# Decoder layer on eight cores: raw x transposed, K/V weights centred on chip, own query product in one f32 product, half of the query rotation on GpSimd, and new orders on all engines

## The chip, the cores and the metric

One Trainium2 chip, all 8 cores, one launch. The cores share no data: each writes its own 128 of the 1024 rows. The metric is the device time of the slowest core in microseconds (us), median of several executions. In the profile PE is TensorE, DVE is VectorE, ACT is ScalarE, POOL is GpSimd, SP is SyncE.

## The reference

One decoder layer on x of 1024 x 512, f32. Attention has 32 query heads on 8 key/value heads, with 16 numbers a head. The feed-forward part has 1792 hidden units and int32 weights in -128..127 with a scale for each row.

```
x = x + layernorm(attention(layernorm(x)))     # q, k rotated (rope), causal softmax, @ Wo.T
x = x + layernorm(ffn(layernorm(x)))           # silu(gate) * up, then down
layernorm(x) = (x - mean) / sqrt(var + 1e-5)   # over the 512 numbers of a row, no weights
```

## The kernel before

Core c owns the rows c, c+8, c+16, ...: 128 query rows. Keys and values of all 1024 rows are computed on every core, in 8 tiles of 128 rows.

**Exact products.** Products of f32 numbers are made of f32r operands split in two: a high part (a cast, on ACT) and a low part (number minus high part, on DVE or POOL). A product is high x high + high x low + low x high, three f32r products (`product_of_high`, `product_of_low`).

**Stage 1, projections.** `SEQ = [0, 1, 2, 3, 4, OWN, 5, 6, 7]` is the order of the tiles, and a step s stands for a place in it. For a step: DVE takes the statistics of the rows (`LN`, L721; `MEAN`, L725; `VAR`, L729) and subtracts the mean (`XN`, L752), PE transposes the centred tile (`XT`, L973), ACT casts it to `xT_hi` (`XH`, L618), DVE makes `xT_lo` (`XL`, L779), PE multiplies with the split weights (`PJ`, L957), and ACT takes the product out of PSUM and scales it with 1/std (`PO`, L626 to L632), which POOL computes by a power (`LN` in POOL's list, L524). For a key tile, POOL rotates the keys (`KR`, L426 to L429), ACT and DVE split them (`KH`, L643; `KL`, L775), PE transposes them (`KT`) and ACT copies them to `kT` (`KE`, L637). The split of the 512 x 256 K/V weights (L608, L757, L558) and of the 512 x 512 query weights (`WQ`, L612, L761) is made beside it. The own tile goes the same way with the query weights; its rotation `QR` is on DVE in two halves, then `QH`, `QL`, the transpose `QT` and the copies `QE` (L651, L784) into `qT`.

**Stage 2, attention.** For each of the 8 key/value heads g: scores in three parts (`S.g.1` 512+256 columns, `S.g.2` 768, `S.g.3` 1024) go to two pairs of PSUM banks, DVE adds the mask and takes the row maxima in place (L795); `MP` splits the maxima (L801, L803), PE transposes them into a row of `qT` through PSUM (`M`, L1056 and ACT L656), so that the second, transposed score product (`ST.g.b`, b = 0 to 4) comes out with the maximum subtracted; ACT takes its exponential (L664), and PE multiplies with the values, for 4 heads at once (`PV.u.b`). The three banks of `M` and `ST` are used in turn, and a turn waits until ACT has read the turn three before. `B` transposes the sums, DVE divides (L818, L820), `AX` transposes again, and `WO` is the output product into bank 3.

**The flag.** `LOOK` steps read every 128 x 1024 piece of the feed-forward weights on ACT (square and sum, L677) or DVE (square and maximum, L812), to see if the weights are small enough for one f32r product; `MOST`, `TURNED` and `FLAG` reduce this to one number, and PE, DVE and SP branch on it (`LARGE`).

**Stage 3, the second layernorm.** Statistics of `WO`'s product, 1/std on POOL, x2 = product * rstd + x2 (L832), statistics of x2, and x2n = x2 - mean (L840), which PE transposes. The mean of the attention output is put back into x2 later on POOL (`shift`, L590, L597).

**Stage 4, feed-forward** in groups of 512, 512, 512 and 256 hidden units, and the last layernorm. This part isn't changed.

**What sets the order.** `schedule()` builds the four lists `PE_STEPS`, `ACT_STEPS`, `DVE_STEPS` and `POOL_STEPS`, which each engine works off in order, waiting on semaphores. SP issues all loads of x and of the attention weights in one queue without a wait (L473), then wo after the last `XN`. The feed-forward weights are loaded from POOL's queue: `GU.0` to `GU.2` (2 MB each, L531), `GU.3` (1 MB) and `DOWN` (3.5 MB, L579). `WARM.n.b` is n bf16 products on zeros into bank b, for the clock of PE.

Of the kernel before, what the change touches and what calls it, by code (L numbers as in the profile page):

```python
# [48 lines left out]
SEQ = [0, 1, 2, 3, 4, OWN, 5, 6, 7]  # L49
# [34 lines left out]
def schedule():  # L84

    pe, act, dve, pool = [], [], [], []
    last = len(SEQ) - 1
    looks = [("LOOK", k) for k in range(len(LOOKS))]

    def score(g, part):  # L90
        if g < NKV:
            pe.append(("S", g, part))
            dve.append(("S", g, part))

    def tile(s):
        return 0 <= s <= last

    def key(s):
        return tile(s) and SEQ[s] != OWN

    pe.append(("WARM", 9, TURNED[1]))
    dve += [("LN", 0), ("MEAN", 0), ("VAR", 0), ("XN", 0), ("LN", 1), ("WKV", 0), ("MEAN", 1), ("XN", 1), ("VAR", 1), ("XL", 0), ("LN", 2),
            ("XL", 1), ("MEAN", 2), ("XN", 2), ("VAR", 2), ("LN", 3), ("WQ", 0), ("MEAN", 3), ("VAR", 3)]
    act += [("WKV",), ("XH", 0)]
    pool += [("LN", 0), ("WKV", 1), ("LN", 1), ("LN", 2)]
    pe += [("XT", 0), ("WARM", 2, TURNED[1])]
    for r in range(last + 1):
        if tile(r + 1):  # L110
            pe.append(("XT", r + 1))
            act.append(("XH", r + 1))
        if r:
            if tile(r + 1):
                dve.append(("XL", r + 1))
            if tile(r + 2):
                dve.append(("XN", r + 2))
            if tile(r + 3):
                dve.append(("LN", r + 3))
            if r < HT:  # L120
                dve.append(("WQ", r))
            if tile(r + 3):
                dve += [("MEAN", r + 3), ("VAR", r + 3)]
        if r < HT:
            act.append(("WQ", r))
        if r == OWN_AT + 1:
            dve.append(("QR", 0))
        if r == OWN_AT + 2:
            dve.append(("QR", 1))
        pe.append(("PJ", r))  # L130
        if r < last - 1:
            act.append(("PO", r))
        if key(r):
            pool.append(("KR", SEQ[r]))
        if tile(r + 3):
            pool.append(("LN", r + 3))
        if key(r - 2):
            pe.append(("KT", SEQ[r - 2]))
            act.append(("KE", SEQ[r - 2]))
        if key(r - 1) and r < last:  # L140
            act.append(("KH", SEQ[r - 1]))
            dve.append(("KL", SEQ[r - 1]))
        if r == OWN_AT + 2:
            act += [("PO", r), ("QH", 0), ("QH", 1)]
            dve += [("QL", 0), ("QL", 1)]
        if r in (0, 2, 4):
            pool.append(("GU", r // 2))

    pe += [("QT",), ("KT", TT - 2)]
    act.insert(act.index(("QH", 1)), ("PO", last))  # L150
    act.insert(act.index(("KE", TT - 3)), ("QE", *QE_ACT[0]))
    act += [("KH", TT - 2)] + [("QE", *at) for at in QE_ACT[1:3]] + [("KH", TT - 1), ("QE", *QE_ACT[3]), ("KE", TT - 2), ("KE", TT - 1)] + [("QE", *at) for at in QE_ACT[4:]]
    dve += [("QE", *QE_DVE[0]), ("KL", TT - 2), ("QE", *QE_DVE[1]), ("KL", TT - 1)]
    pool += [("LATE",), ("GU", 3), ("DOWN",)] + [("WO_SPLIT", h) for h in range(GQ)]

    def shifted(g, *banks):
        if 0 <= g < NKV:
            pe.extend(("ST", g, b) for b in banks)  # L160
            act.extend(("ST", g, b) for b in banks)

    def values(u, b):
        pe.append(("PV", u, b))

    def maxima(g):
        pe.append(("M", g))
        act.append(("M", g))

    for g, part in [(0, 1), (1, 1), (0, 2), (1, 2), (0, 3)]:  # L170
        score(g, part)
        if g or part > 1:
            pe.append(("WARM", 2, TURNED[0]))
        else:
            pe.append(("KT", TT - 1))
    act += looks[:4]
    del looks[:4]
    dve.append(("MP", 0))
    score(1, 3)
    dve.append(("MP", 1))  # L180
    pe.append(("WARM", 2, TURNED[0]))
    for g in range(NKV):
        if g > 1:
            score(g + 1, 2)
        maxima(g)
        if g == 0:
            score(2, 3)
            pe.append(("WARM", 2, TURNED[1]))
        shifted(g - 1, 3, 4)
        if g == CG:  # L190
            values(0, 1)
            values(0, 2)
        if g:
            score(g + 1, 1)
            if g + 1 < NKV:
                dve.append(("MP", g + 1))
        shifted(g, 0, 1)
        score(g + 2, 3 if g else 2)
        if g == CG:
            values(0, 3)  # L200
        shifted(g, 2)
        if g == CG - 1:
            values(0, 0)
# [1030 lines left out]
```

## Time and profile before

| what | value |
|---|---|
| median of 3 runs | 127.61 us (127.52 to 127.86) |
| the profiled execution | 127.62 us |
| its span, slowest core (core 4) | 125.7 us |
| spans of the eight cores | 124.0 to 125.7 us |
| busy on core 4: PE, DVE, ACT, POOL | 105.7, 94.8, 69.4, 42.0 us |
| moved by DMA | 18.04 MB, nearly all before 63 us |

The trace is of one execution, and its times count from the first instruction of the core (the span). The execution took 1.9 us more than the span of its slowest core. An end of a matmul is modelled, so distances between starts are used for PE. A DMA issue is listed with the time from the issue to the landing of its last byte.

### The profile page before, as it was taken

How to read it: one execution, taken by the hardware profiler on the slowest of the kernel's cores; microseconds unless marked ns; L12 is line 12 of the kernel's file. 1: busy time of each engine (PE TensorE's matmuls, PEld its weight loads, DVE VectorE, ACT ScalarE, POOL GpSimd, SP SyncE). 2: the span in 40 equal slices, each digit the busy share in tenths (PEclk: the TensorE clock that was granted, in tenths of full speed). 3: DMA queues.
4: the chain of work that ended last, by engine and by line, in shares of the span. 5: the costliest groups of instructions: out<-in, count | busy, mean ns of one | idle time of the engine just before them, and what ended most of it. 6: DMA issues, size and time to landing. Idle time of an engine off the chain costs nothing.

```text
span 125.7 us, 2119 instructions; the slowest of 8 cores (124.0 to 125.7 us)
## 1 busy us (share of the span) xinstructions
PE 105.7 (84%) x705; PEld 76.8 (61%) x708; DVE 94.8 (75%) x215; ACT 69.4 (55%) x137; POOL 42.0 (33%) x74
## 2 busy tenths in 40 slices
PE   5665999989778798969999998997994999999910
PEld 2135988879667344747745686644542688889800
DVE  5448799967996999999999689996597243637462
ACT  4051578766578997939854299968760122215100
POOL 7831389898869019960000000000004500000020
PEclk9999999999999999999999999999999999999995
DMA  2999999999999999998300000000000000000002
GB/s 90 192 297 265 294 317 248 150 277 314 336 344 323 342 339 339 394 310 310 146 5 0 0 0 5 0 3 0 5 0 0 5 8 0 0 0 0 0 0 83
DMA packets 3900, 18.04 MB, mean 144 GB/s; under 512 B 688, under 2 KB 1456, under 8 KB 2992
## 3 DMA queue, kind: packets, MB, share of 16 engines
q0 software_dynamic: 720, 11.01, 26.6%
q1 hardware_dynamic: 3168, 6.87, 20.7%
q8 instruction: 7, 0.11, 0.4%
q14 instruction: 5, 0.04, 0.1%
HBM read 17.62 MB, written 0.26 MB: 142 GB/s over the span
## 4 chain that ended last, share of the span: by engine, by line
PE 49%; DVE 27%; DMA 8%; issue 6%; ACT 4%; SPq 2%; DVEq 0%; POOL 0%; ACTq 0%
PE bank L957 27%; PE score L957 15%; DMA x_sb<-x 8%; DVE score L795 8%; DVE stats L721 3%; PE score L973 3%; SPq L473 2%; DVE wq_lo L761 2%; DVE xn L752 2%; PE bank L1056 2%; PE bank L973 2%; DVE m_hl L801 2%; DVE looked_dve L812 2%; DVE xT_lo L779 2%; ACT k_st L643 1%
## 5 line engine op out<-in xcount | busy, mean ns | idle before, releaser
L524 POOL TENSOR_TENSOR rstd<-var_eps,expo 128x1 f32<-128x1 f32 x12 | 8.2, 680 | 67.0 <-DVE var_eps L729 66.9
L795 DVE CUSTOM_DVE_ANT_0 score<-score,mask_sb 128x512 f32<-128x512 f32 (+3 forms) x32 | 25.7, 847 | 2.0 <-PE score L957 1.9
L664 ACT ACTIVATE prob<-bank 128x512 f32<-128x512 f32 (+2 forms) x40 | 19.8, 558 | 5.3 <-PE bank L957 4.8
L957 PE MATMUL bank<-no_data 128*128 128x512 bf16 x42 | 13.8, 447 | 3.0 <-issue 1.6
L957 PE MATMUL score<-kT,qT 128*128 128x512 f32 (+1 forms) x48 | 15.3, 399 | 1.1 <-issue 0.8
L957 PE MATMUL bank<-qT,kT 128*128 128x512 f32 (+3 forms) x64 | 16.0, 339 | 0.2 <-ACT qT L656 0.2
L957 PEld LDWEIGHTS bank<-qT,kT 128*128 128x128 f32 x64 | 10.6, 191 | 3.2 <-ACT prob L664 1.5
L973 PE MATMUL bank<-ident_sb,xn 128*128 128x128 f32 x36 | 7.2, 333 | 5.2 <-DVE xn L752 3.2
L973 PEld LDWEIGHTS bank<-ident_sb,xn 128*128 128x128 f32 x36 | 4.8, 166 | 8.2 <-DVE xn L752 5.4
L957 PEld LDWEIGHTS score<-kT,qT 128*128 128x128 f32 x48 | 7.3, 190 | 3.9 <-issue 3.6
L677 ACT ACTIVATE looked<-w_gu_first 128x1024 bf16<-128x1024 f32 x9 | 9.5, 1057 | 0.2
L957 PE MATMUL bank<-prob,v_sb 128*32 128x448 f32 (+7 forms) x128 | 9.0, 410 | 0.0
L957 PEld LDWEIGHTS bank<-no_data 128*128 128x128 bf16 x45 | 4.1, 109 | 7.9 <-issue 5.4
L957 PE MATMUL bank<-late_sb 128*128 128x64 bf16 x64 | 8.8, 199 | 0.0
L721 DVE BATCH_NORM_STATS2 stats<-x_sb 128x6 f32<-128x512 f32 x8 | 5.5, 687 | 4.4 <-DMA x_sb<-x 4.4
L812 DVE CUSTOM_DVE_ANT_0 looked_dve<-w_down 128x1024 bf16<-128x1024 f32 x7 | 8.1, 1219 | 0.0
L618 ACT CAST xT_hi<-bank 128x512 fp32r<-128x512 f32 x9 | 5.3, 586 | 4.2 <-PE bank L973 4.2
L656 ACT CAST qT<-bank 2x512 fp32r<-2x512 f32 x8 | 4.6, 574 | 5.1 <-PE bank L1056 5.0
L779 DVE TENSOR_TENSOR xT_lo<-bank,xT_hi 128x512 fp32r<-128x512 f32 x9 | 6.2, 687 | 1.0 <-ACT xT_hi L618 1.0
L692 ACT ACTIVATE gate_sb<-gate_sb,rstd 128x512 f32<-128x512 f32 (+1 forms) x4 | 2.7, 670 | 7.3 <-DVE gate_sb L875 7.2
L957 PE MATMUL bank<-w_gu_first,x2T_hi 128*128 128x512 f32 x24 | 6.7, 399 | 0.0
L973 PE MATMUL bank<-ident_sb,k_st 128*128 128x128 f32 x32 | 5.0, 278 | 1.7 <-DVE k_st L775 1.7
(140 smaller groups left out, 247.3 us busy)
## 6 DMA issues: line engine op xcount, KB each, us to landing
w_gu_first<-ffn_gu POOLq DMA_DIRECT2D x3, 2048.0 KB, 18.1
w_down<-ffn_down POOLq DMA_DIRECT2D x1, 3584.0 KB, 23.1
x_sb<-x SPq DMA_DIRECT2D x8, 256.0 KB, 10.7
wq_raw<-w_q SPq DMA_DIRECT2D x1, 1024.0 KB, 10.3
wo_raw<-wo SPq DMA_DIRECT2D x1, 1024.0 KB, 14.0
w_gu_last<-ffn_gu POOLq DMA_DIRECT2D x1, 1024.0 KB, 14.0
gate_sc<-gate_scale SPq DMA_DIRECT2D x1, 896.0 KB, 13.3
wkv_raw<-w_kv SPq DMA_DIRECT2D x1, 512.0 KB, 5.7
```

The costliest lines, as they stand in the source:

```text
L524: nc.gpsimd.tensor_tensor(rstd[:, slot:slot + 1], var_eps[:, slot:slot + 1], expo[:], ALU.pow).then_inc(rstd_ready, 1)
L618: nc.scalar.copy(xT_hi[:, s % 2].rearrange("p k q -> p (k q)"), bank[TURNED[s % 2]][:]).then_inc(xhi_ready, 1)
L656: nc.scalar.copy(qT[first:first + 2, g], bank[SHIFTED[turn % 3]][0:2]).then_inc(shifted_read, 1)
L664: nc.scalar.activation(prob[:, g % CG, PROB_AT[b]:PROB_AT[b + 1]], bank[SHIFTED[turn % 3]][:, ST_FIRST[b]:ST_FIRST[b] + ST_WIDTH[b]], ACT. ...
L677: nc.scalar.activation(looked[:, 0:width], look_at(LOOKS[k]).bitcast(F32), ACT.Square, accum_out=squares[:, k:k + 1]).then_inc(look_ready, 1)
L692: nc.scalar.activation(gate_sb[:, n % 2, 0:width], gate_sb[:, n % 2, 0:width], ACT.Silu, scale=rstd[:, RES:RES + 1]).then_inc(silu_ready, 1)
L721: nc.vector.bn_stats(stats[:, slot], src).then_inc(stats_ready, 1)
L779: nc.vector.tensor_tensor(xT_lo[:, s % 2].rearrange("p k q -> p (k q)"), bank[TURNED[s % 2]][:], xT_hi[:, s % 2].rearrange("p k q -> p (k ...
L795: op = nc.vector.tensor_tensor_reduce(sc, sc, mask_sb[:, S - width:S], 1.0, -3 * BIG, ALU.add, ALU.max, rowmax[:, g, qb:qb + 1])
L812: nc.vector.tensor_tensor_reduce(looked_dve[:, k % 2], piece, piece, 1.0, 0.0, ALU.mult, ALU.max, squares[:, at:at + 1]).then_inc(dve_look ...
L957: return nc.tensor.matmul(o, l, r, start=start, stop=stop)
L973: op = nc.tensor.transpose(b[:, P * k:P * (k + 1)], source(k), ident_sb[:])
```

## The change

- `SEQ` becomes `[0, 1, 2, 3, OWN, 4, 5, 6, 7]`: the own tile is step 4, and the key tiles 4 to 7 are steps 5 to 8.
- Key tiles are transposed as they come from memory. So that the product is the same, the mean over the 512 inputs is subtracted from the K/V weights: PE multiplies the raw weights with a matrix of 1/512 (`COL`, true f32, 4 products of 256 columns), DVE subtracts (`WC`, two halves from PSUM), ACT splits (`WH`, 2), DVE and POOL take one half of the low parts each (`WL`). `PJ` of the key tiles then stays three f32r products.
- The own tile is still centred (`XN`, in place in x2). Its product with the query weights is one true f32 product (4 products of 512 columns) instead of 12 f32r ones; `xT_hi`, `xT_lo` and the whole split of the query weights (4 casts on ACT, 4 subtractions on DVE) go, and one ACT copy `XC` comes.
- Half 1 of the query rotation goes from DVE to POOL (`QR.1`); k_cos and k_sin have two buffers.
- SP loads the K/V weights first, then x[0], rope tables, ident, and the rest in order. wo is issued after the last `PO`, not after the last `XN`.
- POOL issues `GU.0` after the first power (`LN.0`) and `GU.1` after `WL`; before, they stood after the first and the third `KR` (`GU.0` before `KR.1`). `DOWN` goes from before the split of wo to its middle.
- `MP` is split in two steps, `MH` and `MP`. `DVE_LOOKS` are 9 `tensor_reduce` steps with absolute value (the last two gate/up pieces and the 7 pieces of down) instead of 12 products with maximum; ACT has 12 LOOKs instead of 9, 4 of them in stage 1, 3 before `M.0`, 5 between `M.0` and `M.4`.
- Second layernorm: y_sb = product - mean on DVE while POOL takes the power, then x2n = y_sb * rstd + x2 in one step. Since x2 is already centred and y_sb has mean 0, x2n needs no subtraction. The mean of the own rows is added back later on POOL.
- New orders of all four lists, written out as text.

The diff, cut to what is spoken of:

```diff
-SEQ = [0, 1, 2, 3, 4, OWN, 5, 6, 7]
+SEQ = [0, 1, 2, 3, OWN, 4, 5, 6, 7]
...
 LOOKS = [("gu", a, PIECE) for a in range(0, 2 * HT * INTER, PIECE)]
-EARLY_LOOKS = 3
-DVE_LOOKS = LOOKS[:EARLY_LOOKS] + [("down", a, PIECE) for a in range(0, FC * HID, PIECE)] + LOOKS[-2:]
-LOOKS = LOOKS[EARLY_LOOKS:-2]
-QT_BANK = [4, 7, 2, 3]
+LOOKS += [("down", a, PIECE) for a in range(0, FC * HID, PIECE)]
+DVE_LOOKS = LOOKS[-9:]
+LOOKS = LOOKS[:-9]
+QT_BANK = [0, 3, 1, 5]
...
-def schedule():
...
+PE_STEPS = steps("""
+WARM.10.5 WARM.7.5 COL XT.0 XT.1 XT.2 PJ.0 PJ.1 XT.3 XT.4 PJ.2 PJ.3 KT.0 KT.1 PJ.4 KT.2 XT.5 XT.6 PJ.5 XT.7 XT.8
+PJ.6 KT.3 QT PJ.7 PJ.8 KT.4 S.0.1 S.1.1 KT.5 S.0.2 KT.6 KT.7 S.1.2 S.0.3 S.1.3 WARM.3.6 S.2.3 WARM.4.6 S.2.2
+WARM.1.6 S.2.1 M.0 WARM.2.6 S.3.3 S.3.2 ST.0.0 ST.0.1 ST.0.2 S.3.1 S.4.3 M.1 ST.0.3 WARM.1.6 ST.0.4 WARM.1.6 ST.1.0
+ST.1.1 S.4.2 ST.1.2 M.2 S.4.1 ST.1.3 ST.1.4 ST.2.0 S.5.3 ST.2.1 S.5.2 ST.2.2 M.3 ST.2.3 S.5.1 ST.2.4 ST.3.0 ST.3.1
+S.6.3 ST.3.2 PV.0.0 PV.0.1 PV.0.2 M.4 ST.3.3 S.6.2 ST.3.4 ST.4.0 PV.0.3 PV.0.4 ST.4.1 S.6.1 S.7.3 ST.4.2 M.5 ST.4.3
+S.7.2 ST.4.4 ST.5.0 ST.5.1 S.7.1 ST.5.2 M.6 ST.5.3 ST.5.4 ST.6.0 ST.6.1 ST.6.2 M.7 ST.6.3 ST.6.4 ST.7.0 ST.7.1
+ST.7.2 PV.1.0 ST.7.3 ST.7.4 PV.1.1 PV.1.2 PV.1.3 PV.1.4 MOST B.0 B.1 WARM.1.4 WARM.3.4 AX WO WARM.4.4 LARGE
+""")
+ACT_STEPS = steps("""
+XH.0 WH.0 WH.1 XH.1 XH.2 PO.0 PO.1 XH.3 KH.0 PO.2 XC PO.3 KH.1 KE.0 KH.2 KE.1 LOOK.0 LOOK.1 PO.4 XH.5 KH.3 XH.6
+LOOK.2 PO.5 KE.2 QH.0 QH.1 XH.7 LOOK.3 XH.8 KE.3 PO.6 QE.0.0 QE.2.0 QE.2.1 KH.4 KH.5 QE.3.0 QE.1.0 PO.7 QE.1.1 PO.8
+KE.4 KE.5 KH.6 KH.7 KE.6 KE.7 LOOK.4 LOOK.5 LOOK.6 M.0 LOOK.7 LOOK.8 ST.0.0 LOOK.9 ST.0.1 ST.0.2 M.1 ST.0.3 ST.0.4
+ST.1.0 ST.1.1 ST.1.2 M.2 ST.1.3 ST.1.4 ST.2.0 ST.2.1 ST.2.2 M.3 ST.2.3 ST.2.4 ST.3.0 ST.3.1 ST.3.2 LOOK.10 LOOK.11
+M.4 ST.3.3 ST.3.4 ST.4.0 OC.0 ST.4.1 ST.4.2 M.5 ST.4.3 ST.4.4 ST.5.0 ST.5.1 ST.5.2 M.6 ST.5.3 ST.5.4 ST.6.0 ST.6.1
+ST.6.2 M.7 ST.6.3 ST.6.4 ST.7.0 ST.7.1 ST.7.2 ST.7.3 ST.7.4 SILU OC.1 AX XU
+""")
+DVE_STEPS = steps("""
+LN.0 MEAN.0 VAR.0 WC.0 WC.1 XL.0 WL LN.1 LN.2 LN.3 MEAN.1 MEAN.2 MEAN.3 LN.4 VAR.1 VAR.2 MEAN.4 XN XL.1 VAR.3 VAR.4
+XL.2 XL.3 KL.0 KL.1 KL.2 LN.5 MEAN.5 VAR.5 LN.6 MEAN.6 VAR.6 QR.0 XL.5 KL.3 LN.7 XL.6 LN.8 MEAN.7 MEAN.8 QL.0 VAR.7
+QL.1 XL.7 QE.0.1 QE.3.1 VAR.8 KL.4 KL.5 XL.8 S.0.1 S.1.1 KL.6 KL.7 S.0.2 S.1.2 S.0.3 S.1.3 MH.0 S.2.3 MH.1 MP.0 MP.1
+S.2.2 S.2.1 S.3.3 MH.2 S.3.2 S.3.1 MP.2 S.4.3 S.4.2 MH.3 MP.3 S.4.1 S.5.3 S.5.2 MH.4 LOOK.0 S.5.1 MP.4 LOOK.1 MH.5
+MP.5 S.6.3 LOOK.2 S.6.2 S.6.1 S.7.3 MH.6 MP.6 LOOK.3 S.7.2 S.7.1 MH.7 MP.7 LOOK.4 LOOK.5 LOOK.6 LOOK.7 LOOK.8 MOST
+TURNED FLAG B.0 B.1 AX Y1_STATS Y1 X2_STATS X2 XU
+""")
+POOL_STEPS = steps("""
+LN.0 GU.0 WL GU.1 LN.1 LN.2 LN.3 LN.4 KR.0 KR.1 KR.2 LN.5 KR.3 LN.6 GU.2 QR.1 LN.7 KR.4 KR.5 LN.8 LATE KR.6 KR.7
+GU.3 WO_SPLIT.0 WO_SPLIT.1 DOWN WO_SPLIT.2 WO_SPLIT.3 Y1 X2 XU
+""")
...
-            load(x_tile(0), x[0], x_loaded[0])
             load(wkv_raw[:], w_kv, wkv_loaded)
...
-            sp.wait_ge(xn_ready, len(SEQ))
+            sp.wait_ge(proj_read, len(SEQ))
             load(wo_raw[:], wo, wo_loaded)
...
+                elif kind == "COL":
+                    pe.wait_ge(averager_ready, 1)
+                    pe.wait_ge(wkv_loaded, 16)
+                    for k in range(HT):
+                        op = mm(bank[OUT_BANK][:, 0:2 * KW], averager[:], wkv_raw[:, k], k == 0, k == HT - 1)
+                    op.then_inc(col_done, 1)
...
+                elif kind == "WC":
+                    n = item[1]
+                    dve.wait_ge(col_done, 1)
+                    tiles = slice(HT // 2 * n, HT // 2 * (n + 1))
+                    nc.vector.tensor_tensor(wkv[:, tiles], wkv_raw[:, tiles], bank[OUT_BANK][:, 0:2 * KW].unsqueeze(1).broadcast_to([P, HT // 2, 2 * KW]),
+                                            ALU.subtract).then_inc(wkv_ready, 1)
...
                     if s == OWN_AT:
-                        pe.wait_ge(wq_lo_ready, HT)
+                        pe.wait_ge(own_xT_ready, 1)
+                        pe.wait_ge(wq_loaded, 16)
+                        for k in range(HT):
+                            op = mm(proj_bank(s), own_xT[:, k], wq[:, k], k == 0, k == HT - 1)
+                        op.then_inc(proj_done, 1)
...
-                    nc.vector.tensor_tensor_reduce(looked_dve[:, k % 2], piece, piece, 1.0, 0.0, ALU.mult, ALU.max, squares[:, at:at + 1]).then_inc(dve_look_ready, 1)
+                    nc.vector.tensor_reduce(largest[:, k:k + 1], look_at(DVE_LOOKS[k]).bitcast(F32), AX_X, ALU.max, apply_absolute_value=True).then_inc(dve_look_ready, 1)
...
                     mean_var(bank[3], ATT)
+                    dve.wait_ge(mean_ready, ATT + 1)
+                    nc.vector.tensor_scalar(y_sb[:], bank[3], mv[:, ATT, 0:1], None, ALU.subtract).then_inc(attn_centred, 1)
                 elif kind == "Y1":
                     dve.wait_ge(rstd_ready, ATT + 1)
-                    nc.vector.scalar_tensor_tensor(out=x2[:], in0=bank[3], scalar=rstd[:, ATT:ATT + 1], in1=x2[:], op0=ALU.mult, op1=ALU.add).then_inc(x2_ready, 1)
+                    dve.wait_ge(attn_centred, 1)
+                    nc.vector.scalar_tensor_tensor(out=x2n[:], in0=y_sb[:], scalar=rstd[:, ATT:ATT + 1], in1=x2[:], op0=ALU.mult, op1=ALU.add).then_inc(x2n_ready, 1)
```

## Rows read from the trace of the kernel before

**Rows 1.** Groups of instructions by line and form: two of DVE's steps of stage 1.
```profile
L752 DVE TENSOR_SCALAR xn<-x_sb,mv 128x512 f32<-128x512 f32 x8 | 4.3, 541 | 0.1
...
L761 DVE TENSOR_TENSOR wq_lo<-wq_raw,wq_hi 128x512 fp32r<-128x512 f32 x4 | 3.1, 768 | 0.0
```

**Rows 2.** POOL in order of time: a power, the weights' low part, a key rotation.
```profile
5.09 0.63 POOL L524 TENSOR_TENSOR rstd<-var_eps,expo 128x1 f32<-128x1 f32 x1
8.21 1.27 POOL L558 TENSOR_TENSOR wkv_lo<-wkv_raw,wkv_hi 128x512 fp32r<-128x512 f32 x1 [2.50 <-ACT wkv_hi L608]
...
37.79 0.46 POOL L426 TENSOR_TENSOR k_cos<-k_raw,rope_k_sb 128x128 f32<-128x128 f32 x1
...
38.89 0.46 POOL L429 TENSOR_TENSOR k_rot<-k_cos,k_sin 128x128 f32<-128x128 f32 x1
```

**Rows 3.** DVE in order of time: last key tile, first scores, a LOOK, last maxima.
```profile
41.11 0.29 DVE L775 TENSOR_TENSOR k_st<-k_rot,k_st 128x128 fp32r<-128x128 f32 x1 [0.50 <-ACT k_st L643]
41.44 0.70 DVE L795 CUSTOM_DVE_ANT_0 score<-score,mask_sb 128x512 f32<-128x512 f32 x1
...
51.51 2.18 DVE L812 CUSTOM_DVE_ANT_0 looked_dve<-w_gu_first 128x1024 bf16<-128x1024 f32 x1
...
77.90 0.16 DVE L803 TENSOR_TENSOR m_hl<-rowmax,m_hl 128x4 fp32r<-128x4 f32 x1
```

**Rows 4.** PE in order of time: warm products, first values, M.7, B.0, last values.
```profile
1.30 4.02 PE L957 MATMUL bank<-no_data 128*128 128x512 bf16 x9 [1.30 <-POOL expo L534]
...
62.62 1.06 PE L957 MATMUL bank<-prob,v_sb 128*32 128x512 f32 x8
...
78.21 0.60 PE L1056 MATMUL bank<-ident_sb,m_hl 128*2 128x128 f32 x4 [0.50 <-DVE m_hl L803]
...
80.78 0.63 PE L973 MATMUL score<-ident_sb,o_sb 128*128 128x128 f32 x4
...
83.12 3.23 PE L957 MATMUL bank<-prob,v_sb 128*32 128x448 f32 x56
```

**Rows 5.** Groups by line and form: ACT's maxima, exponential and LOOK.
```profile
L664 ACT ACTIVATE prob<-bank 128x512 f32<-128x512 f32 x24 | 13.3, 604 | 4.0 <-PE bank L957 3.8
...
L677 ACT ACTIVATE looked<-w_gu_first 128x1024 bf16<-128x1024 f32 x9 | 9.5, 1057 | 0.2
...
L656 ACT CAST qT<-bank 2x512 fp32r<-2x512 f32 x8 | 4.6, 574 | 5.1 <-PE bank L1056 5.0
```

**Rows 6.** The chain that ended last, 91.8 to 98 us: start, us, what.
```profile
91.82 1.17 PE score L957 x5
...
93.01 0.71 DVE stats L721
...
95.61 1.61 issue
97.22 0.38 PE bank L957
```

**Rows 7.** Stretches: length, busy (PE, PEld, DVE, ACT, POOL), clock, DMA share, GB/s.
```profile
0.00:5.00 5.00, 3.69 (x9) 1.19 (x9) 2.89 (x5) 1.28 (x1) 4.35 (x12) 1.00 0.59 123
5.00:10.00 5.00, 2.29 (x7) 1.00 (x6) 2.25 (x4) 1.72 (x3) 1.93 (x3) 1.00 0.95 270
10.00:15.00 5.00, 4.30 (x21) 4.30 (x21) 3.56 (x11) 1.73 (x4) 1.10 (x2) 1.00 0.96 280
32.00:47.00 15.00, 12.03 (x77) 8.73 (x78) 13.13 (x32) 12.57 (x26) 7.39 (x17) 1.00 1.01 338
```

**Rows 8.** DMA queues (packets, MB, share), wo's issue, the loads of x.
```profile
q0 software_dynamic: 720, 11.01, 26.6%
q1 hardware_dynamic: 3168, 6.87, 20.7%
...
wo_raw<-wo SPq DMA_DIRECT2D x1, 1024.0 KB, 14.0
...
DMA to landing us min/median/max: 3.1/10.7/12.4
```

More of the change, by code:

```diff
@@ L73 @@
 LOOKS = [("gu", a, PIECE) for a in range(0, 2 * HT * INTER, PIECE)]
-EARLY_LOOKS = 3
-DVE_LOOKS = LOOKS[:EARLY_LOOKS] + [("down", a, PIECE) for a in range(0, FC * HID, PIECE)] + LOOKS[-2:]
-LOOKS = LOOKS[EARLY_LOOKS:-2]
-QT_BANK = [4, 7, 2, 3]
+LOOKS += [("down", a, PIECE) for a in range(0, FC * HID, PIECE)]
+DVE_LOOKS = LOOKS[-9:]
+LOOKS = LOOKS[:-9]
+EARLY_LOOKS = 0
+QT_BANK = [0, 3, 1, 5]
 QE_ACT = [(0, 0), (2, 0), (2, 1), (3, 0), (1, 0), (1, 1)]
 QE_DVE = [(0, 1), (3, 1)]
-def schedule():
[L86 to L203, printed above, removed]
-        if g == CG:
-            values(0, 4)
-        if g == CG + 1:
-            act.append(("OC", 0))
-    pe.append(("B", 0))
-    values(1, 0)
-    shifted(NKV - 1, 3, 4)
-    for b in range(1, SB):
-        values(1, b)
-    pe += [("B", 1), ("WARM", 4, TURNED[0]), ("AX",), ("WARM", 3, TURNED[0]), ("WO",)]
-    act += looks[:2] + [("OC", 1), ("SILU",), ("AX",)] + looks[2:] + [("XU",)]
-    dve_looks = [("LOOK", k) for k in range(len(DVE_LOOKS))]
-    dve.insert(dve.index(("S", 2, 1)), dve_looks[0])
-    at = dve.index(("S", CG + 1, 1))
-    dve[at:at] = dve_looks[1:EARLY_LOOKS]
-    dve += dve_looks[EARLY_LOOKS:-2] + [("B", 0), ("B", 1), ("AX",)] + dve_looks[-2:]
-    dve += [("Y1_STATS",), ("MOST",), ("TURNED",), ("Y1",), ("FLAG",), ("X2_STATS",), ("X2",), ("XU",)]
-    pe += [("WARM", 5, TURNED[0]), ("MOST",), ("WARM", 5, TURNED[0]), ("LARGE",)]
-    pool += [("Y1",), ("X2",), ("XU",)]
-    return pe, act, dve, pool
@@ L226, with steps, part @@
-PE_STEPS, ACT_STEPS, DVE_STEPS, POOL_STEPS = schedule()
+def steps(text):
+    def part(p):
+        return tuple(int(b) for b in p.split("+")) if "+" in p else int(p) if p.isdigit() else p
+    return [tuple(part(p) for p in word.split(".")) for word in text.split()]
+PE_STEPS = steps("""
+WARM.10.5 WARM.7.5 COL XT.0 XT.1 XT.2 PJ.0 PJ.1 XT.3 XT.4 PJ.2 PJ.3 KT.0 KT.1 PJ.4 KT.2 XT.5 XT.6 PJ.5 XT.7 XT.8
+PJ.6 KT.3 QT PJ.7 PJ.8 KT.4 S.0.1 S.1.1 KT.5 S.0.2 KT.6 KT.7 S.1.2 S.0.3 S.1.3 WARM.3.6 S.2.3 WARM.4.6 S.2.2
@@ L398, in kv_count, with turned_bank, buffer, weights_half @@
             return sum(t != OWN for t in SEQ[:s + 1])
+        def turned_bank(s):
+            return bank[TURNED[s % 2]]
+        def buffer(s):
+            return (kv_count(s) - 1) % 2
+        def weights_half(n):
+            return slice(HT // 2 * n, HT // 2 * (n + 1))
         def keys_bank(t):
@@ L1003, in _ @@
[L1003 to L1008 removed]
+                        pe.wait_ge(own_xT_ready, 1)
```

246 lines of the change are left out of this document (125 added, 121 removed).

## The prediction

> **What bounds the kernel now.** I read the chain of waits first, then each engine's timeline by stages, then the DMA. In stage 1 the chain runs through DVE from 14.6 us to the scores: each tile costs it a statistic, XN (0.54 us), XL, and until step 3 a piece of the query weights' split (0.77 us) [rows 1]. POOL is the other full engine there: a power (0.63) and a key rotation for every tile; the last rotation runs from 37.79 to 39.35, 1.56 us [rows 2], and some earlier ones took up to 2.0. Its result passes ACT and DVE: KL.7 ends at 41.40, and the first score step of DVE starts at 41.44 [rows 3]. I call the end of KL.7 T. Stage 2 is DVE's first, then PE's: DVE works through it without a gap, with a LOOK of 2.18 us in the middle (its likes took 1.22 elsewhere); its last maxima are done at 78.06 [rows 3], M.7 starts on PE at 78.21, and the last values end at 86.4 [rows 4]. I call that P: P = T + 45.0. Then come B, AX and WO; WO ends at 92.97, and I call that W = P + 6.5. In stage 3 the reader is to see that PE's next own work starts at 97.22 = W + 4.25, after 1.61 us of "issue", the branch on the flag [rows 6], while DVE's row is ready at 97.1. The feed-forward part is PE's and stays.
>
> The sum is made against the profiled execution, 127.62 us with a span of 125.7; the median shown is 127.61, so nothing is added between them.
>
> **The change, part by part.**
>
> *Start.* SP's first load is now K/V (512 KB), then x[0]; the two together are what the old order had loaded at 6.9 us. The 17 warm products last from 1.3 to 8.6 at the slow pitch (9 took 4.02 us [rows 4], the 1.2 GHz level); if the clock rises inside them they end earlier, and I take 7.5. COL is 4 true f32 products of 256 columns. The value products are true f32 too: 8 instructions, that is 4 products of 512 columns on 4 column groups, took 1.06 us with their tail [rows 4]. If the groups ran side by side, a column costs 1.67 ns, and if one after the other 0.42. So COL is 0.4 to 1.7 us and the own product (4 x 512 columns) 0.9 to 3.4 us, against about 2.7 for the 12 f32r products now. I take the upper ends: 1.7 and 3.4. By the Trainium skill, "FP8 and Floating Point Precision", section "TensorE Precision Notes", true f32 needs 4 passes; with that the sum stays at these upper ends. COL ends at 9.2, WC.0 and WC.1 (0.65 each) at 10.6, WH.1 at 11.4, and the low half on POOL (1.27 [rows 2], lengthened while DVE's half runs) at 13.1. PJ.0 starts at 13.1, it was 11.47. DVE then makes LN.1 to LN.4, XN, XL.1 and reaches VAR.4 at 16.4, so POOL has the four powers done and starts KR.0 at 17.6 (before 15.2). KR.0 to KR.2 end at 23.0; DVE comes to LN.5 behind KL.2 at 23.7.
>
> *The loads.* GU.0 is issued at 9 us instead of 18.2, GU.1 right after WL at 14. By 10.5 us 2.1 MB have come [rows 7], just the K/V weights, x[0..3], the tables and the own tile (2.03 MB). Still to come before x[4] is in: the query weights and x[4], 1.33 MB, now beside 4.19 MB of GU.0 and GU.1. In the old order all x tiles had landed at 19.8 at the latest (last issue at 7.4, longest 12.4 [rows 8]), about when the first GU bytes came, so this trace has no x tile beside them. The nearest row for an SP load beside GU loads is wo: 1024 KB in 14.0 us [rows 8], at 338 GB/s in all [rows 7]; less the 2.2 us that x[0] needed beyond its bytes (3.1 us for 256 KB, 0.9 at 280 GB/s), that is 89 GB/s. x[4] then lands at 10.5 + 14.9 = 25.4. The bounds: equal shares give 19.4 (no wait behind DVE's 23.7), and all of GU.0 and GU.1 ahead gives 10.5 + 5.52 MB at 310 GB/s = 28.3.
>
> *From x[4] to T.* POOL has LN.5 ahead of KR.3, so it waits. From x[4]: statistics and hand-over 1.1, power 0.6, KR.3 1.65, LN.6 0.65, GU.2 0.9, QR.1 2.35 (256 and 128 columns, by the slope between the 64, 128 and 512 column rows): 7.3. QR.1 is new on POOL; ACT stands at QH.1 for it, and behind QH.1 are XH.7, LOOK.3, XH.8, KE.3 and PO.6, 3.9 us with it, so PO.6 ends at +11.3 and KR.5 at +13. Then ACT: KH.5, QE.3.0, QE.1.0, PO.7 to +15.1; KR.6 and KR.7 3.4 (LN.8, the mask's memset and LATE hide behind ACT), KH.7 and KL.7 0.6: T = x[4] + 19.0. That is 44.4 in the forecast, 3.0 later than now; 42.7 if x[4] is early; 47.3 at the other bound. What DVE saves (8 x 0.54 and 4 x 0.77 [rows 1]) gives nothing here: POOL and ACT are the chain.
>
> *Stage 2.* Before T, DVE has done S.0.1 and S.1.1: -2.1. The 2.18 us LOOK is out of the first part: -2.1 (the later LOOKs lie where DVE waited for PE). Against it: M.0 stands behind S.2.1 on PE, +0.4; and ACT has LOOK.7 to LOOK.9 between M.0 and ST.0.1, 3 x 1.2 (1.06 and its reading 0.19), on top of 0.57 and 0.60 a step [rows 5]. ACT is then late for M.1, the three banks pass it on, and S.4.2 stands behind ST.1.1 on PE: +1.6 for DVE. M.7 comes at T + 34.5 (it was 36.8). B.0 leaves PE's last stretch, -0.5 (0.63 with its tail [rows 4]): P = T + 42.3, 2.7 less. LOOK.4 to LOOK.8 end at T + 40.2 and MOST at 41.1, covered by 1.2 us; if that cover went, P + 0.65 would move with them. wo is issued some 10 us later, DOWN at about 53 instead of 40.9; alone on the queues it is in at 66, and LOOK.2 wants it at T + 25 = 70. TURNED and FLAG stand ahead of B.0 on DVE: +0.1, W = P + 6.6. The `MH`/`MP` split costs nothing; it fills a hand-over.
>
> *Stage 3.* Statistic 0.71, mean and variance 0.25, power and hand-overs to W + 1.75; the centring (0.48 to 0.70, I take 0.6) lies beside the power; Y1 0.75: x2n at W + 2.6. PE: 4 warm products 0.85 and the branch 1.61 [rows 6], the flag being ready: W + 2.5, against 4.25 now. With x2n the gain is 1.5; the bounds are 1.3 and 1.7.
>
> *Sum:* 127.62 + 3.0 (T) - 2.7 (stage 2) + 0.1 - 1.5 = **126.5 us**.
>
> **The rivals.**
>
> 1. *The POOL queue takes the loads (slower, 0.25).* A packet of q0 is 15.3 KB, one of q1 2.2 KB [rows 8]. If the engines give each queue a packet in turn, SP gets an eighth, and x[4] comes only when GU.0 and GU.1 are drained: 28.3, T 47.3, 129.4 us. Against it stands wo's 14 us, a quarter of the bytes. It decides for slower from x[4] at 26.9. The Trainium skill, "DMA: Bandwidth & Descriptors", section "Queues, rings and completion order", states such turns at packet granularity.
> 2. *Shares are near equal, or the POOL issue comes later (faster, 0.25).* x[4] is there before 23.7, T is 42.7, and the sum 124.8. If POOL also loses its other waits (for KL.2 and PO.6, 3 us), 122. For it: SP's queue is deep, wo was alone in it.
> 3. *Stage 2 keeps its length (slower, 0.12).* DVE's and ACT's waits after the five early LOOKs eat the 2.7: P = T + 45, 129.2.
> 4. *The branch stays the price of stage 3*, or the own product in f32 is only as fast as bounded above: 1.5 less gain, 128.0. Within the forecast's range (0.04 on its own).
>
> **How the numbers follow.** Forecast 0.34 near 126.5, its own range 125.5 to 127.6. A measurement can tell 0.3%, that is 127.2 and 128.0. Faster: 0.24 of rival 2, 0.28 of the forecast, 0.03 of the others: 0.55. Same: 0.06 + 0.04 + 0.04 = 0.14. Slower: 0.31. The range takes in rival 2's sum with 1.5 us more for POOL's waits and rival 1: 123.3 to 129.4.
>
> **What would show it.** PJ.0 at 13.1; LN.5 idle for DMA after 23.7 and ending at 26; POOL idle 23 to 27.5; ACT idle at QH.1 until POOL's q rotation; KL.7 at 44.4 with the first scores done before; M.7 34.5 after it; warm products after the branch 2.5 after WO. I am wrong if DVE doesn't wait for x[4], if wq holds PE beyond 24, if S.4.2 doesn't wait for ACT, or if LOOK.2 waits for w_down.

## The result and the profile after

| | before | after |
|---|---|---|
| median of the runs | 127.73 us (4 runs, 127.52 to 129.14) | 132.44 us (4 runs, 132.02 to 132.65) |
| ratio | | 1.034, 95% interval 1.0297 to 1.0384 |
| the profiled execution | 127.62 us | 132.02 us |
| spans of the cores | 124.0 to 125.7 us | 128.3 to 130.2 us |

The change makes the kernel 3.4% slower. I had forecast 126.5 us, 1.1 faster, in a range up to 129.4.

With the marks of the prediction (T the end of `KL.7`, P the end of the last values, W the end of `WO`) the difference divides cleanly. Means over the eight cores of each profiled execution, in us:

| | T | P - T | W - P | x2n's transposes - W | span |
|---|---|---|---|---|---|
| before | 41.2 | 44.4 | 6.6 | 4.47 | 124.9 |
| after | 47.9 | 43.9 | 6.5 | 2.72 | 129.4 |
| difference | +6.7 | -0.5 | -0.1 | -1.75 | +4.5 |

So the loss lies before T, stage 2 gave little, stage 3 gave what was hoped. On the slowest cores (4 before, 2 after) it is +7.3, -1.05, -0.1 and -1.75.

GpSimd's queue in the kernel after, core 2, in order of time (start, duration, what, and in brackets the idle time ahead and what ended it):

```profile
6.89 0.79 POOL L439 DMA_DIRECT2D w_gu_first<-ffn_gu  x1 [0.31 <-POOL rstd L432]
11.51 1.46 POOL L466 TENSOR_TENSOR wkv_lo<-wkv,wkv_hi 128x512 fp32r<-128x512 f32 x1 [3.83 <-ACT wkv_hi L520]
12.92 0.58 POOL L439 DMA_DIRECT2D w_gu_first<-ffn_gu  x1
...
21.93 0.46 POOL L337 TENSOR_TENSOR k_rot<-k_cos,k_sin 128x128 f32<-128x128 f32 x1
30.52 0.55 POOL L432 TENSOR_TENSOR rstd<-var_eps,expo 128x1 f32<-128x1 f32 x1 [8.13 <-DVE var_eps L637]
```

`GU.0` is issued at 6.9 us, `GU.1` at 12.9. After `KR.2` GpSimd has nothing to do for 8.13 us. What it waits for stands in VectorE's row, and in the landing times of x's tiles (view of the tile x_sb):

```profile
29.34 0.69 DVE L629 BATCH_NORM_STATS2 stats<-x_sb 128x6 f32<-128x512 f32 x1 [5.73 <-DMA x_sb<-x]
```
```profile
DMA to landing us min/median/max: 3.7/15.1/23.8
```

Before, the loads of x took 3.1 us at least, 10.7 in the median and 12.4 at most [rows 8]; now one takes 23.8. x[4] is in at 29.3, not at the forecast's 25.4. So it is on six cores (27.9 to 29.3). On cores 0 and 4 x[4] was in at 23.4 and 22.2, and x[5] was the tile that came at 28.9 and 29.2; T is 47.3 and 47.8 there, as on the others. From x[4]'s statistic on, T comes 19.3 us later on core 2, near the forecast's 19.0. The chain that ended last says where the time went in one row, and ends stage 3 as planned (start, duration, what):

```profile
5.59 23.73 DMA x_sb<-x
29.34 0.70 DVE stats L629
...
96.07 3.03 PE score L867 x12
99.12 0.71 DVE stats L629
100.22 0.67 DVE y_sb L737
101.00 0.76 DVE x2n L742
101.80 0.66 PE score L883 x4
```

In [rows 6] 1.61 us of "issue", the branch, stood in this stretch; it is now over before x2n is there. The bigger f32 products show their pitch here (TensorE, core 2):

```profile
7.43 1.89 PE L867 MATMUL bank<-wkv_raw,averager 128*128 128x256 f32 x8
...
13.23 0.55 PE L867 MATMUL score<-wkv_hi,xT_hi 128*128 128x256 f32 x1 [1.21 <-POOL wkv_lo L466]
...
23.59 3.60 PE L867 MATMUL score<-wq,own_xT 128*128 128x512 f32 x8
```

The products behind these two start at 9.16 and 27.03. From start to next start `COL` takes 1.7 us and the own product 3.4, so 1.7 ns a column, with the granted clock at 1.00 in both: the upper ends of my bounds. That is 0.86 us for 512 columns, four times the 0.22 us of a bf16 product of 512 columns (three took 0.65 us in the chain of the kernel before). "FP8 and Floating Point Precision" of the Trainium skill, section "TensorE Precision Notes", gives true f32 4 passes, and these rows agree. `PJ.0` starts at 13.2 (forecast 13.1).

For all that follows: in 47 of 61 executions of the kernels built on the changed one (in none of its own four, and in none of 32 of those built on the kernel before) one or more pairs of neighbouring cores ran at a mean granted clock of 0.80 to 0.85 and took 5 to 10 us longer, for a reason that stays open, so marks and spans of a run are means over the other cores of its profiled execution, and only whole times from executions without such a pair are compared.

### The profile page after: what moved, and what is told of

The parts are those of the page before. It is cut to its first block, busy times and chain, and to the rows that moved or that the text cites. A ratio compares the mean times of both kernels' runs of the same rounds, so it can differ in the third digit from the quotient of the medians.

```text
span 130.2 us, 2080 instructions; the slowest of 8 cores (128.3 to 130.2 us)
## 1 busy us (share of the span) xinstructions
PE 108.2 (83%) x709; PEld 77.9 (60%) x709; DVE 82.4 (63%) x188; ACT 69.8 (54%) x139; POOL 40.2 (31%) x77
## 3 DMA queue, kind: packets, MB, share of 16 engines
q0 software_dynamic: 720, 11.01, 27.4%
## 4 chain that ended last, share of the span: by engine, by line
PE 49%; DMA 18%; DVE 11%; ACT 10%; issue 5%; SPq 3%; DVEq 0%; POOL 0%; ACTq 0%
PE bank L867 29%; DMA x_sb<-x 18%; PE score L867 13%; SPq L381 3%; DVE score L704 3%; PE score L883 3%; PE bank L986 3%; DVE stats L629 3%; ACT qT L559 2%; ACT kT L545 2%; ACT prob L572 2%; PE bank L883 1%; DVE xT_lo L674 1%; ACT looked L585 1%; ACT k_raw L539 1%
## 5 line engine op out<-in xcount | busy, mean ns | idle before, releaser
L432 POOL TENSOR_TENSOR rstd<-var_eps,expo 128x1 f32<-128x1 f32 x12 | 7.0, 587 | 74.5 <-DVE var_eps L637 74.2
L572 ACT ACTIVATE prob<-bank 128x512 f32<-128x512 f32 (+2 forms) x40 | 19.8, 560 | 1.8 <-PE bank L867 1.3
L867 PE MATMUL bank<-qT,kT 128*128 128x512 f32 (+3 forms) x64 | 16.6, 340 | 0.3
L867 PE MATMUL bank<-no_data 128*128 128x512 bf16 x42 | 13.2, 450 | 1.3 <-POOL expo L442 1.3
L585 ACT ACTIVATE looked<-w_gu_first 128x1024 bf16<-128x1024 f32 x12 | 12.7, 1058 | 0.2
L526 ACT CAST xT_hi<-bank 128x512 fp32r<-128x512 f32 x8 | 4.7, 584 | 14.3 <-PE bank L883 9.9
L719 DVE TENSOR_REDUCE largest<-w_down 128x1 f32<-128x1024 f32 x7 | 8.1, 1211 | 0.0
L883 PE MATMUL bank<-ident_sb,x_sb 128*128 128x128 f32 x32 | 5.2, 293 | 3.4 <-issue 1.8
L674 DVE TENSOR_TENSOR xT_lo<-bank,xT_hi 128x512 fp32r<-128x512 f32 x8 | 5.5, 685 | 2.5 <-ACT xT_hi L526 2.4
L867 PE MATMUL score<-wkv_hi,xT_hi 128*128 128x256 f32 x16 | 5.8, 376 | 1.2 <-POOL wkv_lo L466 1.2
L867 PE MATMUL bank<-w_gu_first,x2T_lo 128*128 128x512 f32 x24 | 6.4, 390 | 0.0
## 6 DMA issues: line engine op xcount, KB each, us to landing
w_down<-ffn_down POOLq DMA_DIRECT2D x1, 3584.0 KB, 13.7
x_sb<-x SPq DMA_DIRECT2D x8, 256.0 KB, 15.1
```

The source lines that it names most:

```text
L432: nc.gpsimd.tensor_tensor(rstd[:, slot:slot + 1], var_eps[:, slot:slot + 1], expo[:], ALU.pow).then_inc(rstd_ready, 1)
L526: nc.scalar.copy(xT_hi[:, buffer(s)].rearrange("p k q -> p (k q)"), turned_bank(s)[:]).then_inc(xhi_ready, 1)
L572: nc.scalar.activation(prob[:, g % CG, PROB_AT[b]:PROB_AT[b + 1]], bank[SHIFTED[turn % 3]][:, ST_FIRST[b]:ST_FIRST[b] + ST_WIDTH[b]], ACT. ...
L585: nc.scalar.activation(looked[:, 0:width], look_at(LOOKS[k]).bitcast(F32), ACT.Square, accum_out=squares[:, k:k + 1]).then_inc(look_ready, 1)
L674: nc.vector.tensor_tensor(xT_lo[:, buffer(s)].rearrange("p k q -> p (k q)"), turned_bank(s)[:], xT_hi[:, buffer(s)].rearrange("p k q -> p ...
L719: nc.vector.tensor_reduce(largest[:, k:k + 1], look_at(DVE_LOOKS[k]).bitcast(F32), AX_X, ALU.max, apply_absolute_value=True).then_inc(dve_ ...
```

## The experiments

| kernel | T | P - T | x2n - W | span |
|---|---|---|---|---|
| before | 41.2 | 44.4 | 4.47 | 124.9 |
| after | 47.9 | 43.9 | 2.72 | 129.4 |
| b_gu_early | 52.1 | 43.7 | 4.48 | 135.2 |
| a_looks_late | 48.4 | 48.1 | 2.72 | 134.0 |
| a_gu_late | 44.4 | 47.6 | 2.72 | 129.6 |
| a_8looks | 48.1 | 44.3 | 2.72 | 130.0 |
| a_8looks_gu_late | 43.9 | 43.5 | 2.72 | 124.9 |
| a_8looks_gu1_late | 44.4 | 44.1 | 2.72 | 126.1 |
| a_gu1_late | 45.2 | 44.0 | 2.72 | 126.8 |
| a_gu_pieces | 45.9 | 44.2 | 2.72 | 127.6 |
| a_moved | 44.8 | 43.3 | 2.72 | 125.7 |
| a_moved_qr | 44.3 | 43.2 | 2.72 | 125.0 |
| a_7looks | 48.3 | 43.8 | 2.72 | 129.8 |
| b_norm | 41.3 | 44.2 | 5.24 | 127.1 |
| b_stage3 | 41.2 | 44.3 | 2.72 | 124.8 |
| b_stage3_pad | 41.3 | 44.4 | 2.72 | 123.5 |
| b_pad | 41.4 | 44.2 | 4.45 | 125.0 |

Names with a are edits of the kernel after, with b of the kernel before. T of single cores of one execution lies within 0.9 us of the mean, in the a kernels up to 1.8, so a difference of 0.5 us between two means of T is hardly more than nothing.

### The early loads

**b_gu_early: the loads alone, in the kernel before.**

```
-    pool += [("LN", 0), ("WKV", 1), ("LN", 1), ("LN", 2)]
+    pool += [("LN", 0), ("GU", 0), ("WKV", 1), ("GU", 1), ("LN", 1), ("LN", 2)]
```

> The kernel before with one change: POOL issues GU.0 after LN.0 and GU.1 after its part of the weights' split, as the changed kernel does. Theory L: the query weights and the x tiles of steps 4 to 8 land late (the last x at about 31), stage 1 ends 3 to 7 us later, 131 to 135 us. If the early issue is harmless by itself (rival): 127.6 within 0.6.

138.05 us, ratio 1.0813 (1.0772 to 1.0855): 8% slower from two moved words, and more than the 131 to 135 us that I had expected, as T comes 11 us later and not 3 to 7. VectorE waits twice for x, and TensorE idles so much that its granted clock falls to a mean of 0.67 and 0.57, in part to the 1.2 GHz level (VectorE, then stretches as in [rows 7], core 4):

```profile
22.11 0.69 DVE L721 BATCH_NORM_STATS2 stats<-x_sb 128x6 f32<-128x512 f32 x1 [8.58 <-DMA x_sb<-x]
27.65 0.69 DVE L721 BATCH_NORM_STATS2 stats<-x_sb 128x6 f32<-128x512 f32 x1 [2.98 <-DMA x_sb<-x]
```
```profile
10.00:20.00 10.00, 6.04 (x32) 5.84 (x32) 2.93 (x8) 3.66 (x9) 2.57 (x6) 0.67 1.02 327
20.00:30.00 10.00, 4.21 (x20) 3.81 (x20) 4.84 (x13) 1.73 (x4) 2.79 (x7) 0.57 0.98 308
```

The queues move 308 to 327 GB/s all the while: the bytes are not slower, they are the wrong ones. P - T is 43.7 for 44.4, and stage 3 is that of before.

**a_looks_late and a_gu_late: the same question from the other side.** ScalarE's first four pieces of the weight search read what `GU.0` brings, so they were moved out of stage 1 first (a_looks_late), then the loads as well (a_gu_late; the start of GpSimd's list):

```
-LN.0 GU.0 WL GU.1 LN.1 LN.2 LN.3 LN.4 KR.0 KR.1 KR.2 LN.5 KR.3 LN.6
+LN.0 WL LN.1 LN.2 LN.3 LN.4 KR.0 GU.0 KR.1 KR.2 LN.5 KR.3 GU.1 LN.6
```

> The changed kernel with LOOK.0 to LOOK.3 of ACT moved out of stage 1 (12 LOOKs now spread over stage 2), GU.0 and GU.1 still early. Control for a_gu_late. If the loads of x[4] to x[7] are the cause (theory L), x[4] still lands at 29 and the four LOOKs (4.8 us of ACT, of which only LOOK.3 lies on the path from QH.1 to PO.6) give back about 1.2 us at the end of KL.7, and stage 2 may lose as much: 131.0 to 133 us. If ACT's crowded stage 1 is the cause (rival A), 128 to 129.

> As a_looks_late, and GU.0 stands after KR.0, GU.1 after KR.3 on POOL, so that x[4] to x[7] have the queues almost alone. Theory L: x[4] lands before 20, DVE's LN.5 no longer waits for it, KL.7 ends at 41.5 to 43 instead of 48.6, and the kernel is 5 to 7 us faster than a_looks_late: 125 to 127 us. Rival A or rival Q (the rotation on POOL holds the chain whatever the loads do): within 1.5 us of a_looks_late.

T falls by 4.0 us from one to the other (48.4 to 44.4), as the loads would have it. But stage 2 is 4 us longer in both, so both times miss what I had expected: 137.9 us for 131 to 133, and 131.84 and 133.51 for 125 to 127. Most of it (3.5 us) lies between `MP.7` and the last values, where I had put three of the pieces directly ahead of `M.5`, `M.6` and `M.7`. My edit was unclean; the next pair is the same without that side effect.

**a_8looks and a_8looks_gu_late.** Both leave out the four pieces of the search that ScalarE does in stage 1; the second has the loads late, as above.

```
-LOOKS = LOOKS[:-9]
+LOOKS = LOOKS[4:-9]
```

> The changed kernel without the four pieces of the weight search that ScalarE does in stage 1 (left out of the work, so the other steps keep their places); the gate/up loads stay early. Both theories: x[4] still lands at about 29, the last key is ready (T) at 47 to 48.7 and the time is 131.5 to 132.5 us. Partner of the next run.

> As its partner (four pieces left out), but the first gate/up load is issued after KR.0 and the second after KR.3. If the early loads are the price (x[4] late by the POOL queue's packets), T comes 4.5 to 5.5 us earlier and the time is 127 to 128.5 us. If the end of stage 2 is bound by something that doesn't start at T (ScalarE's own work, the landing of w_down), the time falls by under 3 us: above 129.

T 48.1 against 43.9, spans 130.0 against 124.9: 5 us by the place of two loads. The pieces themselves are free (a_8looks: 132.08 and 133.25 us, as the kernel after). The whole times of a_8looks_gu_late, 134.52 to 136.49 us, can't be set against the expected 127 to 128.5, for the reason given with the result.

**a_8looks_gu1_late: which load.** `GU.0` stays early, `GU.1` goes behind `KR.3`.

> The changed kernel without four pieces of the weight search (left out, as a_8looks), with GU.0 early as in the change and only GU.1 moved behind KR.3. If GU.0's 2 MB alone take SP's share until they are drained, half of the loss stays: the last statistic of x between the two partners (34.2 to 36.1 and 30.7 to 33.0 on their undisturbed cores), T at 44.5 to 46.5. If only GU.1 matters because GU.0 is in before x[4] is wanted, T is that of the partner with both late (43.9 to 44.9). If GU.0 alone holds x[4] behind VectorE's need, T stays at 47 or more.

T 44.4, against 43.9 with both late. 128.65 to 130.03 us, ratio 1.0094 (1.005 to 1.0137). Its statistic of x[4] comes without a wait for the load:

```profile
23.24 0.68 DVE L629 BATCH_NORM_STATS2 stats<-x_sb 128x6 f32<-128x512 f32 x1
```

`GU.0` costs T nothing that stands clear of the scatter. It does hold x[4] back: with both loads late x[4] is in at 15.7 to 16.8, here at 22.1 to 23.6. But that is just when VectorE comes to it. `GU.1` takes it on to 27.9 to 29.3 in the kernel after (on cores 0 and 4 it does so to x[5]). With x[4] early another length appears. The own product now holds its followers (TensorE's row, then theirs, core 0):

```profile
23.30 3.60 PE L867 MATMUL score<-wq,own_xT 128*128 128x512 f32 x8
```
```profile
26.94 0.69 ACT L534 ACTIVATE q_raw<-score,rstd 128x512 f32<-128x512 f32 x1 [2.85 <-PE score L867]
31.97 0.37 ACT L539 ACTIVATE k_raw<-score,rstd 128x128 f32<-128x128 f32 x1 [2.78 <-PE score L867]
```
```profile
34.20 0.80 POOL L432 TENSOR_TENSOR rstd<-var_eps,expo 128x1 f32<-128x1 f32 x1 [3.08 <-DVE var_eps L637]
```

From x[4]'s statistic to T it takes 21.3 us here (19.8 to 22.6 on the six cores), not the 19.3 of the kernel after, in which the wait for x[4] hid that product. So T stays 3 us behind the kernel before. That the product is the reason is read from these rows; no run has it shorter or elsewhere.

**a_gu1_late: the same in the whole kernel.** One word of the kernel after is moved, nothing is left out.

> The changed kernel, whole, with one word moved: GU.1 behind KR.3 on GpSimd. If the second gate/up load alone is the price of the early loads, T comes 3.5 to 4.5 us earlier than in the changed kernel (42.5 to 45.2 instead of 47.3 to 48.7), stage 2 keeps its T + 43.9 and stage 3 its WO + 2.7, and the time is 127.5 to 129 us: no loss against the kernel before, and no gain. If stage 2 gets longer by what T gains (VectorE waiting for weights that now come later), it is over 130.5.

T 45.2, P - T 44.0, spans 126.8 against 129.4: 2.6 us by one word, and stage 2 doesn't take it back. Its whole times, 134.95 to 138.07 us, can't be set against the expected 127.5 to 129, for the reason given with the result, so the gain is shown in spans alone.

**a_gu_pieces: how the load takes the share.** `GU.0` and `GU.1` in four DMAs each, rows of 4 KB instead of 16.

```
-                pool.dma_start(dst, ffn_gu[:, cols]).then_inc(gu_loaded[n], 16)
+                for a in range(0, dst.shape[1], PIECE if n < 2 else dst.shape[1]):
+                    ...
+                    pool.dma_start(dst[:, a:z], ffn_gu[:, cols.start + a:cols.start + z]).then_inc(gu_loaded[n], 16)
```

> The changed kernel with GU.0 and GU.1 each issued as four DMAs of 1024 columns (rows of 4 KB instead of 16 KB); places, bytes and queue are the same, GpSimd issues six DMAs more. If SP's queue gets a packet in turn with the GpSimd queue, smaller GU packets give the x tiles a larger share: the last x tiles land some 3 to 5 us earlier, T at 43.5 to 46 and 128 to 130.5 us. If the bytes queued ahead are what counts, x and T stay where they are (T 47 to 48.7, 132 us), or are 1 us later by the extra issues.

```profile
q0 software_dynamic: 1584, 11.01, 28.2%
q1 hardware_dynamic: 3168, 6.87, 20.0%
...
x_sb<-x SPq DMA_DIRECT2D x8, 256.0 KB, 10.7
```

The same 11.01 MB now come in 1584 packets instead of 720 [rows 8], and x's median landing is 10.7 us instead of 15.1. x[4] is in at 19.6 to 22.3. T falls by 2.0 us to 45.9, with the bytes, the queue and the places unchanged; 130.74 us in the one execution that counts. The six further issues put `GU.1`'s last piece at 13.7 to 14.7 us, where the whole `GU.1` was issued at 11.9 to 13.4: too little to bring x[4] 7 us forward.

The packets can also be counted (view of the DMAs). In the kernel after, core 2, from 12 to 24 us:

```profile
q0 software_dynamic: 228, 3.47, 86.8%
q1 hardware_dynamic: 231, 0.46, 15.3%
```

And in the kernel before, core 4, from 37 to 45 us, while wo is on SyncE's queue:

```profile
q0 software_dynamic: 116, 1.69, 65.1%
q1 hardware_dynamic: 117, 0.96, 34.5%
```

Both times the two queues get a packet each in turn, 228 to 231 and 116 to 117. What differs is SyncE's packet: 8 KB for wo, 2 KB for a tile of x, and 128 bytes for the query rope table, whose 128 packets stand ahead of x[4] and take as many turns as a tile. So a queue gets its share by the packet, and large packets on one queue starve small ones on another. The rule of the Trainium skill, "DMA: Bandwidth & Descriptors", section "Queues, rings and completion order", that an engine goes round its queues at packet granularity, is borne out by these rows.

### Stage 2 and the query rotation

**a_moved and a_moved_qr.** a_moved is the whole kernel with both loads late, ScalarE's pieces cut to 9, VectorE's raised to 12 (two in its waits), and `DOWN` ahead of the split of wo. a_moved_qr has `QR.1` on VectorE besides (from the middle of GpSimd's list, against the kernel after):

```
-KR.3 LN.6 GU.2 QR.1 LN.7
+KR.3 GU.1 LN.6 GU.2 LN.7
```

> The changed kernel, whole, with the gate/up loads late, ScalarE's pieces cut from 12 to 9 and all behind its last key, VectorE's raised from 9 to 12 with two of them in its waits, and w_down issued ahead of the split of the output weights. If the loads were the only large price, this keeps the 4.5 us in T and the 1.8 us in stage 3: T at 43, last values at T + 43.5, 126.5 to 128 us. If the centred weights cost stage 1 more than that, T stays 1.6 us behind the kernel before even so, and the time can't pass 126.

> As a_moved, but the second half of the query rotation is on VectorE again, as in the kernel before. If GpSimd's chain sets T, as the prediction had it, T comes 1.5 to 2.4 us earlier (a_moved: 43.2 to 45.4) and the undisturbed cores' spans fall from 125.9 to about 124. If ScalarE's chain is as long, T moves by less than 0.7.

a_moved: T 44.8 for an expected 43, P - T 43.3, spans 125.7, that is 0.8 over the kernel before; 129.2 us in the one execution that counts, over the expected 126.5 to 128. The rotation moves T by 0.5 only, where 1.5 to 2.4 were expected if GpSimd's chain set T. VectorE then does that work, so the run shows that GpSimd alone wasn't the chain, and the 2.35 us that I had put on the path were not the price of the rotation's place. The spans of a_moved_qr are 125.0, and 128.16 and 128.59 us were measured. The best that I could make of the changed kernel is no faster than the kernel before.

**a_7looks: does ScalarE bind stage 2?** `LOOK.7` to `LOOK.11` are left out of the kernel after, 6.1 us of ScalarE's time.

```
-LOOKS = LOOKS[:-9]
+LOOKS = LOOKS[:-14]
```

> The changed kernel without the five pieces of the weight search that ScalarE does inside stage 2 (LOOK.7 to LOOK.11, 6.1 us of its time; left out of the work). If ScalarE binds the second half of stage 2, the last values come 2 to 5 us nearer to T (T + 39 to T + 42 instead of T + 43.9) and the time falls to 128 to 130.5. If VectorE's scores bind it, P stays at T + 43.5 or more and the time within 0.5 us of 132.4.

P - T is 43.8 for 43.9, and the time 132.8 us: nothing. So ScalarE isn't the bound. The stretch from T to `MP.7` in two equal parts (columns as in [rows 7]), in the kernel before, after and in a_7looks:

```profile
41.40:59.80 18.40, 15.85 (x100) 10.38 (x101) 18.01 (x44) 15.36 (x29) 8.43 (x8) 1.00 1.01 338
59.80:78.10 18.30, 17.91 (x163) 11.92 (x160) 16.12 (x45) 12.17 (x25) 0.00 (x0) 1.00 0.06 24
```
```profile
48.70:66.40 17.70, 15.28 (x91) 9.54 (x90) 16.11 (x40) 14.24 (x27) 7.97 (x9) 1.00 0.94 280
66.40:84.10 17.70, 17.53 (x168) 12.39 (x167) 15.09 (x39) 15.28 (x31) 0.00 (x0) 1.00 0.07 23
```
```profile
48.20:65.90 17.70, 15.16 (x90) 9.50 (x90) 16.14 (x39) 10.75 (x21) 7.96 (x9) 1.00 0.93 271
65.90:83.70 17.80, 17.62 (x168) 12.51 (x167) 15.22 (x39) 13.22 (x27) 0.00 (x0) 1.00 0.10 37
```

In the second half TensorE is busy 17.5 to 17.9 of 17.7 to 18.3 us in all three, whatever the others do. VectorE is full in the first half of the kernel before only (18.0 of 18.4); after, it isn't (16.1 of 17.7). The whole stretch is 1.3 us shorter on these two cores and 0.6 in the mean of the eight. By these rows what VectorE is spared beyond that ends at TensorE's own work; no run with less work on TensorE tests it.

### Stage 3 alone

**b_norm: the row in one step, in the kernel before.** The own tile is centred in place, `MOST`, `TURNED` and `FLAG` stay where they were.

```
+                    nc.vector.tensor_scalar(y_sb[:], bank[3], mv[:, ATT, 0:1], None, ALU.subtract).then_inc(shift_ready, 1)
...
-                    nc.vector.tensor_scalar(x2n[:], x2[:], mv[:, RES, 0:1], None, ALU.subtract).then_inc(x2n_ready, 1)
```

> The kernel before with only the second layernorm's row in one step (centred product on DVE beside POOL's power, then x2n in one instruction; the own tile centred in place). PE's branch on the flag (1.61 us of issue after the last warm products, which wait for the flag) stays where it was. If the gain of stage 3 (1.75 us from the end of WO to the transposes) is DVE's row: 125.9. If it is the flag moved ahead of the branch: 127.2 to 127.6. I expect the second, since in the kernel before the branch ends at 97.2 and the row at 97.1.

130.27 us, ratio 1.0193 (1.0151 to 1.0236): the step that was to win 1.5 us loses 2.4, and neither 125.9 nor my 127.2 to 127.6 came. The subtraction of 0.74 us stands ahead of `MOST` on VectorE, so the flag is late, and TensorE does nothing that counts until the branch is over (core 1):

```profile
94.50 0.27 PE L1098 MATMUL score<-ident_sb,w_most 128*1 128x128 f32 x1 [0.84 <-DVE w_most L854]
94.61 1.24 PE L957 MATMUL bank<-no_data 128*128 128x512 bf16 x5
97.23 1.03 PE L957 MATMUL bank<-no_data 128*128 128x512 bf16 x2 [1.38 <-issue]
98.06 1.06 PE L973 MATMUL score<-ident_sb,x2n 128*128 128x128 f32 x4
```

x2n was ready at 95.8, 3.2 us behind `WO`, where it took 4.1 on core 4 of the kernel before: the row is 0.9 us sooner, and nothing takes it up. On five cores the transposes start 0.6 us later than before, by the later flag. On cores 1, 2 and 5 they start 0.9 to 1.0 later and take up to 1.06 us instead of 0.60; on core 1 the granted clock is 0.50 from 98 to 100 us, the 1.2 GHz level. Of the 2.2 us by which the mean span grows, 0.8 are this step, 0.3 the lower clock behind it on three cores, and the greater part, 1.2, the landing of the last write, which has another cause (below).

**b_stage3: the flag early as well.** `MOST` between `AX` and `WO` on TensorE, ahead of `B.0` on VectorE, four of ScalarE's late pieces and one of VectorE's put into stage 2, and four warm products ahead of the branch instead of ten.

```
-    pe += [("B", 1), ("WARM", 4, TURNED[0]), ("AX",), ("WARM", 3, TURNED[0]), ("WO",)]
+    pe += [("B", 1), ("WARM", 4, TURNED[0]), ("AX",), ("MOST",), ("WARM", 3, TURNED[0]), ("WO",)]
...
+    dve += dve_looks[EARLY_LOOKS + 1:] + [("MOST",), ("B", 0), ("B", 1), ("TURNED",), ("FLAG",), ("AX",)]
```

> The kernel before with the one-step row of the second layernorm and with the flag made early: MOST, TURNED and FLAG stand ahead of DVE's AX, PE's part between AX and WO, four of ScalarE's pieces (LOOK) moved into its waits of 1.3 to 1.8 us in stage 2. If stage 3 gains by the early flag (my theory), the transposes of x2n start at WO's end + 2.7 instead of + 4.47 and the kernel is 1.3 to 1.8 us faster than before: 125.9 to 126.4 us. If the one-step row alone were the gain, the run with the row alone would have shown it (it was 2.5 us slower). If the pieces in ScalarE's waits lengthen stage 2, the gain is eaten: 127.5 or more.

x2n's transposes start at W + 2.72, 1.75 us sooner than before, as in the kernel after. With ten warm products (0.22 us each) and the 1.61 us of the branch they could hardly have started before W + 3.8, an estimate from these rows, so the fewer warm products are part of the gain; no run has the early flag with ten of them. Yet the time is 127.91 us for an expected 125.9 to 126.4, ratio 1.0013 (0.9974 to 1.0052): no gain. The last product of the kernel ends earlier, and then the output isn't there. The two writes' least, median and longest landing (view of the tile out) in b_stage3, core 0, with the queues in the 1 us from 122 on, and the writes in the kernel before, core 4:

```profile
DMA to landing us min/median/max: 1.8/3.2/4.5
```
```profile
q14 instruction: 1, 0.01, 13.4%
q1 hardware_dynamic: 28, 0.01, 5.0%
```
```profile
DMA to landing us min/median/max: 1.7/1.8/1.8
```

The first write lands in 1.8 us as before; the second, the last of the kernel, takes 4.5 here and 2.8 to 4.5 on the eight cores. In its window lies a load of instructions (q14), and 13.4% of 16 engines in 1 us is 2.1 us on one of them. That load starts 1.3 to 1.5 us behind the issue of the last write on every core, and the write is later the longer it takes: 2.8 us where the load takes 0.4 to 0.5, 3.1 at 0.8, 3.5 and 3.7 at 1.2 and 1.3, 4.5 at 2.1. In b_norm it lies there too, and the last write takes 2.8 to 3.8 us. In the kernel before such a load comes at 125.2 to 126.9, when the last write has landed.

**b_stage3_pad and b_pad.** 24 small memsets at VectorE's start, where it waits for x[0]; in b_stage3_pad with the edits of b_stage3, in b_pad alone.

```
+            for n in range(24):
+                nc.vector.memset(pad[:, n:n + 1], 0.0)
```

> The kernel before with the one-step row and the early flag (as b_stage3), and 24 small memsets on VectorE at its start, where it waits for x[0]. In b_stage3 the last down product ends 1.2 to 2.9 us earlier than before on every core, but the two output writes take 2.3 to 3.2 us to land instead of 1.8, with an instruction load in their window on core 0. If that load is the cause, shifting VectorE's instructions by 24 moves it: writes land in 1.8 us again and the time is 126.0 to 126.8. If it is not, or the load belongs to another engine, the time stays 127.9.

> Control for b_stage3_pad: the kernel before with the 24 small memsets on VectorE alone. Its output writes land in 1.8 us already and no instruction load lies in their window, so by the theory of the instruction load nothing is there to win: 127.4 to 128.1 us, landing 1.8. If the memsets speed anything else up (the start, another load), the time falls by over 0.5 us and part of b_stage3_pad's 2.0 us isn't stage 3's.

b_stage3_pad: **125.99 us**, ratio 0.9862 (0.9829 to 0.9894). The last write lands in 1.8 to 1.9 us on all cores, and that load of instructions has gone to 108.4 to 110.6 us. b_pad: 127.55 us, 0.9982 (0.9957 to 1.0008), the same as before. So the memsets win nothing in the kernel before, and b_stage3_pad's gain (2.0 us between the medians, 1.4 to 2.2 by the ratio) is stage 3's. By the marks it is 1.75 in stage 3 less 0.2 between P and W. It is faster than both kernels. Which engine the load of instructions belongs to wasn't looked at beyond this: VectorE's count moves it.

## Why the prediction was wrong

- **The start** held: `PJ.0` 13.2 for 13.1, `COL` and the own product at the upper bounds, `KR.0` at 17.5 for 17.6.
- **The loads** are the step that failed, the term +3.0 for T, which measured +7.3 on the slowest cores. I took 89 GB/s for x[4] from wo's 14 us, a share in bytes. But the queues get a packet each in turn, wo's packets are 8 KB and x's 2 KB, and the table ahead of x[4] takes 128 turns for 16 KB. So wo was no neighbour for x. The right argument stood in rival 1, which I had rated 0.25. Its x[4] at 28.3 and T at 47.3 came as 29.3 and 48.7 on the slowest core. Its 129.4 us was still 3.0 too low, by these 1.4 and by what stage 2 didn't give. Only the second load does the harm; the first, which I had counted as well, brings x[4] later but not too late.
- **From x[4] to T** came out at 19.3 for 19.0, but this agreement is partly luck: with `QR.1` off GpSimd T moves by 0.5, not 2.35, and with x[4] early it takes 21.3, by the rows because of the own product. With x[4] early T measured 43.9 to 45.2, so rival 2's 42.7 was 1.2 to 2.5 too early and its 124.8 us too low. Even without the late load the change wins nothing.
- **Stage 2** was the second term that failed: it was to give 2.7 and gave 0.5 (1.05 on the slowest cores). I took VectorE's savings (2.1 for the first scores, 2.1 for the LOOK) to its end, though I had written that TensorE binds the later part. The +1.6 for ScalarE's pieces between `M.0` and `ST.0.1` was wrong too: without the five pieces nothing changes. `B.0` leaving TensorE's last stretch (0.5) gave nothing: P came 8.4 us behind `MP.7`, before 8.3.
- **Stage 3** gave 1.75 for 1.5, just over its upper bound of 1.7. The mechanism was right: before, the branch ended at 97.2 and the row at 97.1, so neither alone could win more than some 0.4, and b_norm, with the row alone, won nothing. Both had to come earlier, as in b_stage3. I had named the flag's part only as "the flag being ready".
- The covers that I named held: VectorE's pieces ended ahead of P, and w_down didn't stop `LOOK.2` in the kernel after (with T 4 us earlier, in a_gu_late, it did on three cores, for 1.4 to 2.4 us).

## What to carry to other kernels

A bulk load issued early isn't free because its queue is another one: count the packets, not the bytes, of every small load that is still under way, and put the bulk behind the last tile that the first stage waits for. A saving counts only up to the engine that is full in that stretch, so take busy time by halves of a stage before carrying a saving to its end. Work ahead of a branch should be ordered by what the branch needs first: one subtraction ahead of the flag turned a row that was ready 0.9 us sooner into transposes that start 0.6 us later. And a loss at the end of a kernel should be split before it is explained, as half of b_norm's wasn't its own.

## What I hadn't expected

- **Instruction loads collide with the output.** A load of 0.01 MB on one DMA engine made the last 128 KB land 1.0 to 2.7 us later, and 24 memsets at the start moved it away. "Runtime: NRT & Kernel Launch" of the Trainium skill, section "Instruction fetch mechanics", has the cost of such a load mostly hidden; in b_stage3 and b_norm one isn't, so two kernels that differ by a few instructions can differ by 1 to 2 us at the end for that alone (b_stage3 and b_stage3_pad: 1.9 us between the medians).
- **Small casts beside GpSimd.** VectorE's cast of 128x4 maxima took 0.85 us on core 2 of the kernel after instead of 0.17, next to GpSimd's split of wo. That was read, not tested.
